# Two sequences in opposite quadrants in the block inverse of a gated delta-rule layer, with another order of the turn

**Trace summary.** One profiled execution on the slowest core, in us unless ns is written; L12 is line 12 of the kernel. 1 busy time (PEld: TensorE's weight loads), 2 busy tenths in 40 slices (PEclk: granted clock), 3 DMA queues, 4 the chain that ended last, 5 costly groups with the idle time before them and its releaser, 6 DMA issues. The chain is left out here.

```text
span 308.5 us, 8547 instructions; the slowest of 8 cores (302.1 to 308.5 us)
## 1 busy us (share of the span) xinstructions
PE 276.4 (90%) x3112; PEld 224.4 (73%) x3112; DVE 228.1 (74%) x805; ACT 187.1 (61%) x519; POOL 159.8 (52%) x364
## 2 busy tenths in 40 slices
PE   7795888799999999999998999999998598998882
PEld 6685676589768777886896688778866487887761
DVE  0389778866997898889789968997898338524783
ACT  1441393856777676779578766966775518363533
POOL 7036772878097838756773977287657700000000
PEclk9798999959999999999999999999999979999997
DMA  6338004800445072317404330711001000000001
GB/s 150 114 65 279 5 1 99 246 2 0 110 164 165 3 243 85 111 23 255 163 1 147 131 108 0 243 62 44 2 0 48 24 4 3 0 0 2 0 2 34
DMA packets 20137, 24.20 MB, mean 78 GB/s; under 512 B 1696, under 2 KB 15680, under 8 KB 20096
## 3 DMA queue, kind: packets, MB, share of 16 engines
q1 hardware_dynamic: 19504, 23.47, 24.4%
q10 hardware_dynamic: 592, 0.20, 0.3%
HBM read 23.36 MB, written 0.29 MB: 77 GB/s over the span
## 5 line engine op out<-in xcount | busy, mean ns | idle before, releaser
L1034 DVE SCALAR_TENSOR_TENSOR conv<-bank,taps_w,conv 128x254 f32<-128x254 f32 (+2 forms) x192 | 76.8, 468 | 7.8 <-ACT conv L797 7.6
L455 PE MATMUL bank<-xT,w_in 128*128 128x256 f32 x256 | 65.4, 402 | 2.8 <-issue 1.1
L455 PEld LDWEIGHTS bank<-xT,w_in 128*128 128x128 f32 x256 | 48.8, 201 | 10.6 <-issue 4.0
L373 POOL TENSOR_TENSOR own<-AT,half_of 32x256 f32<-32x256 f32 x32 | 28.5, 890 | 47.2 <-issue 39.3
L397 POOL TENSOR_TENSOR inv<-inv,prod 128x120 f32<-128x120 f32 (+14 forms) x120 | 46.3, 386 | 9.4
L394 POOL TENSOR_TENSOR prod<-rowb,inv 128x120 f32<-128x120 f32 (+14 forms) x120 | 38.7, 322 | 17.1 <-POOL inv L397 0.4
L797 ACT ACTIVATE conv<-bank,taps_w 128x256 f32<-128x256 f32 x62 | 25.8, 467 | 19.1 <-PE bank L455 19.1
L640 PE MATMUL bank<-wo,xgT 128*128 128x256 f32 x128 | 30.2, 386 | 2.8 <-ACT xgT L867 2.8
L460 PE MATMUL bank<-w_in,xT 128*128 128x512 f32 x64 | 30.2, 594 | 0.0
L640 PEld LDWEIGHTS bank<-wo,xgT 128*128 128x128 f32 x128 | 23.5, 190 | 7.4 <-ACT xgT L867 4.5
L810 ACT ACTIVATE mixed<-conv 128x512 f32<-128x512 f32 x32 | 20.0, 626 | 8.6 <-DVE conv L1034 8.0
(11 more groups left out here) (200 smaller groups left out, 531.4 us busy)
## 6 DMA issues: line engine op xcount, KB each, us to landing
w_in<-L_attn_W_qkvz SPq DMA_DIRECT2D x16, 512.0 KB, 7.3
w_in<-L_attn_W_qkvz SPq DMA_DIRECT2D x16, 256.0 KB, 5.2
wo<-L_attn_W_out SPq DMA_DIRECT2D x8, 512.0 KB, 4.2
egb<-eg_scratch SPq DMA_DIRECT2D x14, 256.0 KB, 7.6
w2s<-L_ffn_w SPq DMA_DIRECT2D x1, 704.0 KB, 5.6
w1s<-L_ffn_w SPq DMA_DIRECT2D x1, 640.0 KB, 5.4
w3s<-L_ffn_w SPq DMA_DIRECT2D x1, 640.0 KB, 4.9
x_sb<-x SPq DMA_DIRECT2D x1, 256.0 KB, 3.4
```

The lines of the kernel that those rows point to most:

```text
L373: last = pool.tensor_tensor(own[rows].rearrange("p h n t -> p h (n t)"), AT[f.par][rows, :, rows], half_of[rows].rearrange("p (a n) t -> p ...
L455: last = nc.tensor.matmul(bank[j % 2][:, i * TOK:(i + 1) * TOK], w_in[f.par][:, k, tile_of(j, i), :], xT[:, k, :], start=(k == 0), stop=(k ...
L1034: dve.scalar_tensor_tensor(out=z[:, seqs, s:T], in0=y[:, seqs, 0:T - s], scalar=taps_w[:, TAPS - 1 - s, ch:ch + 1], in1=z[:, seqs, s:T], o ...
```

**Timings so far.**

| what | us |
|---|---|
| median of 3 runs | 309.87 |
| the profiled execution | 310.28 |
| its span on the slowest core (core 4) | 308.5 |
| spans of the eight cores | 302.1 to 308.5 |
| TensorE (PE) busy | 276.4 (90%) |
| VectorE (DVE) busy | 228.1 (74%) |
| ScalarE (ACT) busy | 187.1 (61%) |
| GpSimd (POOL) busy | 159.8 (52%) |
| VectorE: convolution taps, 192 instructions | 76.8 |
| VectorE: row shuffles, 120 instructions | 17.4 |
| VectorE: scan of the decays, 7 instructions | 16.0 |
| TensorE: 64-wide products and merges, 128 passes each | 10.0 and 9.1 |
| TensorE: 32-wide products and merges, 256 passes each | 5.5 and 5.5 |
| TensorE: 16-wide products and merges, 512 passes each | 6.0 and 6.0 |
| TensorE waits for a transposed tile before the 16-wide product, 2 times | 3.5 (longest 3.1) |
| TensorE waits for X32 before the 32-wide merge, 2 times | 3.2 (longest 2.1) |
| TensorE waits for the SiLU before the key products, once | 3.6 |

**Reference program.**

```python
qkvz = x @ W_qkvz                       # q, k: 16 heads; v, z: 32 heads; 128 each
q, k, v = silu(causal_conv(q, k, v))    # 4 taps
beta, g = sigmoid(b), -exp(A_log) * softplus(a + dt_bias)
q, k = l2norm(q) * 128**-0.5, l2norm(k)
def step(S, t):                         # S: 128 x 128 for each value head
    S = S * exp(g_t)
    delta = (v_t - k_t @ S) * beta_t
    S = S + outer(k_t, delta)
    return S, q_t @ S
x = rmsnorm(o * silu(z)) * (1 + norm_w) @ W_out
```

**Patch.** For sequence 1 the rows of every unit are kept with their four quarters of 32 in reversed order (the key and value SiLU write them so, and beta, the identity and the key products follow), while the columns keep their order. So a merge of sequence 1 reads and writes other quarters of the partitions than one of sequence 0, and a pair of units shares the columns of a PSUM bank. The 16-wide product moves from bank 5 to bank 3. The order of the work changes on all four engines: the key products and key scores of the next turn come at the end of a turn, ahead of the transposed inverse; the 16-wide product comes at the end of the turn too; the first merge leads the turn; the 32-wide merge comes ahead of the output transposes; the sums over the feed-forward weights move to the middle of ScalarE's turn; and two more groups of idle matmuls are issued in the first full turn.

```diff
+        self.eyes = sb("eyes", [P, d.NB, P])
+        self.ident = self.eyes[:, 0, :]
...
+        STEP32 = ((0, 0, 1), (0, 2, 3), (1, 3, 2), (1, 1, 0))
+        TOP, LOW = slice(0, 2 * Q), slice(2 * Q, T)
+        STEP64 = ((0, TOP, LOW), (1, LOW, TOP))
...
# PE: the 32-wide product (and the 32-wide merge likewise)
-                for i in range(HB):
-                    for q in (0, 2):
-                        rows, low = slice(q * Q, (q + 1) * Q), slice((q + 1) * Q, (q + 2) * Q)
-                        last = nc.tensor.matmul(x_bank(b)[low, i * Q:(i + 1) * Q], AT[b.par][rows, i, low], T64[rows, i, 0:Q],
+                if 1 <= b.it < STEPS - 1:
+                    pe.wait_ge(xg_done, 2 * b.it)
+                for g in range(G):
+                    for seq, q, l in STEP32:
+                        rows, low, i = quarter(q), quarter(l), g * NB + seq
+                        last = nc.tensor.matmul(x_bank(b)[low, g * Q:(g + 1) * Q], AT[b.par][rows, i, low],
+                                                T64[rows, i, at_col(q):at_col(q) + Q], start=True, stop=True)
# PE: the 64-wide merge (and the 64-wide product likewise)
-                for i in range(HB):
-                    last = nc.tensor.matmul(bank[7][TOP, i * 2 * Q:(i + 1) * 2 * Q], X64[LOW, i, :], U[b.par][LOW, i, LOW],
+                for g in range(G):
+                    for seq, rows, low in STEP64:
+                        last = nc.tensor.matmul(bank[7][rows, g * 2 * Q:(g + 1) * 2 * Q], X64[low, g, :], U[b.par][low, g * NB + seq, low],
# ACT: the key and value SiLU
-                nc.scalar.activation(mixed[:, j, :], conv[:, j, :], ACT.Silu).then_inc(silu_done, 1)
+                if j == 1:
+                    nc.scalar.activation(mixed[:, j, :], conv[:, j, :], ACT.Silu).then_inc(silu_done, 1)
+                    return
+                to, src = (w[:, j, :].rearrange("p (i b t) -> p b i t", i=KH, b=NB) for w in (mixed, conv))
+                nc.scalar.activation(to[:, 0], src[:, 0], ACT.Silu)
+                to, src = (w[:, 1].rearrange("p i (q t) -> p i q t", t=Q) for w in (to, src))
+                nc.scalar.activation(to[:, :, ::-1, :], src, ACT.Silu).then_inc(silu_done, 1)
# ACT: the copies into U
+                for seq, q, l in STEP32:
+                    last = nc.scalar.activation(of_seq(U[b.par][quarter(q), :, quarter(l)], seq), pairs(bank[7][quarter(q)], Q), ACT.Copy)
...
+                for seq, rows, low in STEP64:
+                    last = nc.scalar.activation(of_seq(U[b.par][rows, :, low], seq), pairs(bank[7][rows], 2 * Q), ACT.Copy)
# DVE: X64 (X32 likewise)
-                dve.tensor_scalar(X64[2 * Q:T], units(x_bank(b)[2 * Q:T], 2 * Q), -1.0, None, ALU.mult).then_inc(xm_done, 1)
+                dve.tensor_scalar(X64[:], pairs(x_bank(b), 2 * Q), -1.0, None, ALU.mult).then_inc(xm_done, 1)
# DVE: key scores of sequence 1 in two instructions
+                    if i == 0 and kb % NB == 1:
+                        for h in range(2):
+                            last = dve.scalar_tensor_tensor(out=in_rows(to[:, h], 1), in0=decays[:, h].rearrange("p (q t) -> p q t", t=Q),
...
# PE, order of a turn after the change
+                    merge16(b); gram(f, 1); turn_queries(f); project(f, 3)
+                    x32(b); project(f, 4); merge32(b); turn_out(f, b, c)
+                    project(a, 0); out_proj(c, 0); x64(b); out_proj(c, 1)
+                    values(f); project(a, 1); merge64(b); project(a, 2); gram(a, 0)
+                    solve(b); read_out(b); x16(f); project(f, 5)
# PE, order of a turn before
-                    x16(b); gram(f, 0); gram(f, 1); merge16(b); turn_queries(f); project(f, 3); project(f, 4)
-                    x32(b); turn_out(f, b, c); out_proj(c, 0); out_proj(c, 1); merge32(b)
-                    project(a, 0); x64(b); values(f); project(a, 1); merge64(b); project(a, 2)
-                    solve(b); read_out(b); project(f, 5)
# DVE, order of a turn after the change
+                    taps(f, 2); variance(f, c); set_t16(b); spread_rows(f); set_x32(b); norm_out(f, c)
+                    scores(f, 1); set_t32(b); taps(f, 3); set_x64(b); taps(a, 0); query_eps(f)
+                    scan(a); taps(a, 1); key_norms(a); scores(a, 0); turn_inverse(f); gate_out(b); set_l16(f)
# DVE, order of a turn before
-                    set_l16(b); variance(f, c); key_norms(f); scores(f, 0); set_t16(b); norm_out(f, c)
-                    scores(f, 1); spread_rows(f); set_x32(b); taps(f, 3); set_t32(b); set_x64(b); taps(a, 0); query_eps(f)
-                    taps(a, 1); scan(a); gate_out(b); turn_inverse(f); taps(a, 2)
# ACT, order of a turn after the change
+                    set_u16(b); square_queries(f); roots(f, c); tap0(f, 3); silu(f, 2); gate(f, 0); set_u32(b)
+                    copy_out(c); tap0(a, 0); sum_weights; silu(f, 3); right_sides(f); tap0(a, 1); set_u64(b)
+                    silu(a, 0); tap0(a, 2); copy_u(b); silu(a, 1); gate(f, 1); square_out(b)
# ACT, order of a turn before
-                    set_u16(b); roots(f, c); square_queries(f); tap0(f, 3); copy_out(c); gate(f, 0); set_u32(b)
-                    silu(f, 3); tap0(a, 0); right_sides(f); tap0(a, 1); set_u64(b)
-                    silu(a, 0); tap0(a, 2); copy_u(b); silu(a, 1); square_out(b); gate(f, 1); silu(a, 2); sum_weights
```

More of the change, by code:

```diff
@@ L164, in attention @@
         L16 = sb("L16", [P, HB, Q])
-        X32 = sb("X32", [P, HB, Q])
-        X64 = sb("X64", [P, HB, 2 * Q])
+        X32 = sb("X32", [P, G, Q])
+        X64 = sb("X64", [P, G, 2 * Q])
         in_low = sb("in_low", [P, NQ])
@@ L210, in units, with pairs, of_seq, in_rows @@
             return mat[:, at:at + HB * n].rearrange("p (h n) -> p h n", n=n)
+        def pairs(mat, n):
+            return mat[:, 0:G * n].rearrange("p (g n) -> p g n", n=n)
+        def of_seq(mat, b):
+            return mat.rearrange("p (g b) t -> p b g t", b=NB)[:, b]
+        def in_rows(cols, b):
+            return cols if b == 0 else cols.rearrange("p (q t) -> p q t", t=Q)[:, ::-1, :]
+        def quarter(q):
+            return slice(q * Q, (q + 1) * Q)
+        STEP32 = ((0, 0, 1), (0, 2, 3), (1, 3, 2), (1, 1, 0))
+        TOP, LOW = slice(0, 2 * Q), slice(2 * Q, T)
+        STEP64 = ((0, TOP, LOW), (1, LOW, TOP))
+        def at_col(q):
+            return q % 2 * Q
         def out_bank(c, n):
             return bank[(2 - 2 * n) if c.it == STEPS - 2 else 6 + n]
+        def x16_bank(b):
+            return bank[1 if b.it == STEPS - 1 else 3]
         def x_bank(b):
@@ L371, in own_blocks @@
                 for q in range(NQ):
-                    rows = slice(q * Q, (q + 1) * Q)
+                    rows = quarter(q)
                     last = pool.tensor_tensor(own[rows].rearrange("p h n t -> p h (n t)"), AT[f.par][rows, :, rows],
@@ L533, in x16 @@
                         rows = slice(q * Q, (q + 1) * Q)
[L534 removed]
+                        last = nc.tensor.matmul(x16_bank(b)[rows, i * BASE:(i + 1) * BASE], AT[b.par][rows, i, rows], T16[rows, i, 0:BASE],
                                                 start=True, stop=True)
@@ L566, in merge32 @@
                 pe.wait_ge(u0_set, b.it + 1)
                 pe.wait_ge(xm_done, XM * b.it + 2)
-                for i in range(HB):
-                    for q in (0, 2):
-                        rows, low = slice(q * Q, (q + 1) * Q), slice((q + 1) * Q, (q + 2) * Q)
-                        last = nc.tensor.matmul(bank[7][rows, i * Q:(i + 1) * Q], X32[low, i, :], U[b.par][low, i, low],
+                for g in range(G):
+                    for seq, q, l in STEP32:
+                        rows, low, i = quarter(q), quarter(l), g * NB + seq
+                        last = nc.tensor.matmul(bank[7][rows, g * Q:(g + 1) * Q], X32[low, g, :], U[b.par][low, i, low],
@@ L572, in merge32 @@
                                                 start=True, stop=True)
                 last.then_inc(u_done, 1)
-            TOP, LOW = slice(0, 2 * Q), slice(2 * Q, T)
             def x64(b):
                 pe.wait_ge(t1_set, b.it + 1)
-                for i in range(HB):
-                    last = nc.tensor.matmul(x_bank(b)[LOW, i * 2 * Q:(i + 1) * 2 * Q], AT[b.par][TOP, i, LOW], T64[TOP, i, :],
-                                            start=True, stop=True)
+                for g in range(G):
+                    for seq, rows, low in STEP64:
+                        i = g * NB + seq
+                        last = nc.tensor.matmul(x_bank(b)[low, g * 2 * Q:(g + 1) * 2 * Q], AT[b.par][rows, i, low], T64[rows, i, :],
+                                                start=True, stop=True)
@@ L588, in merge64 @@
                 pe.wait_ge(u1_set, b.it + 1)
-                for i in range(HB):
-                    last = nc.tensor.matmul(bank[7][TOP, i * 2 * Q:(i + 1) * 2 * Q], X64[LOW, i, :], U[b.par][LOW, i, LOW],
-                                            start=True, stop=True)
+                if 1 <= b.it < STEPS - 1:
```

(94 more changed lines are left out.)

62 lines of the change are left out of this document (31 added, 31 removed).

**After the run.** New time over old: 1.0474, so slower.

The changed kernel takes 325.03 us, the median of 4 runs (324.54 to 325.43); beside it the kernel before took 310.07. The ratio is 1.0474, with a 95% interval of 1.0420 to 1.0528: 4.7% slower. The prediction was 302.8 us with a range to 308.5.

The account below looks back on a forecast made before the run. TensorE was taken to bound the steady turns: 1.5 us saved less 0.6 to 0.9 waiting, net 0.7 to 0.9 over eight turns, 6 to 7 us; isolated waits 1 us more, half lost at the start: 302.8 us, range 297.5 to 308.5.

Parts of the forecast that it names:

- the sum of TensorE's new waits: Before the output transposes in each turn: 0.6 to 0.9 us of waiting, set against 1.5 us saved.
- The saving on TensorE: In the merges: the 64-wide pair saves about 0.5 us each, the 32-wide pair 0.25 each, together 1.5 us a turn.
- The added work: Split copies and SiLUs on ScalarE, busy 61% of the span: 1.1 us more a turn, off TensorE.
- The wait for the scaling: Before the output transposes: scaling (1.22 us) now follows row shuffles and X32, so TensorE waits 0.6 to 0.9 us a turn.
- The start: Filling of the pipeline: the longer start costs half of the 1 us hoped for from the isolated waits.
- isolated waits: TensorE's waits for transposed tiles and X32 (3.5 and 3.2 us) may partly go, 1 us more gained.
- The strongest way to end slower: Key scores ahead of transposed inverse and output gate make VectorE pace setter; 0.5 us net wait a turn, 314 us; slower: 0.10.
- TensorE bounds the kernel: In steady turns of 28.24 us TensorE waits little, so a turn shortens by what leaves it, unless a new wait eats it.

**Why the prediction was wrong.**

The change made the kernel 4.7% slower, 325.03 us against 310.07. The main cause is the new order of the work: it leaves TensorE, which sets the pace, waiting 3.6 us in every steady turn, and 3.8 us once at the start, for work of ScalarE and VectorE. With three small edits of the order and of one bank, and the pairing untouched, the same kernel took 305.47 us, a ratio of 0.9861 to the kernel before in place of 1.0474. The term of the prediction that failed is the sum of TensorE's new waits: 0.6 to 0.9 us a turn was set against 1.5 us saved, and 3.6 came, 1.0 of it forecast and 2.6 put at nothing. Point by point:

- **The saving on TensorE was right.** Some 1.5 us a turn was expected from running the merges of both sequences in opposite quadrants. The 64-wide product went from 1.14 to 0.68 us and the 32-wide from 0.69 to 0.45; two of each make 1.4 us a turn. TensorE's work in a turn, forecast as 26.5 us, is 26.5.
- **The added work was right in size and wrong in what it means.** ScalarE was expected to get 1.1 us more a turn, and to have room, being busy 61% of the span. It got about that (a SiLU of 626 ns became one of 417 and one of 401, the copies of the 32-wide merge went from two of 373 to four of 264). But the busy share says nothing about when an engine is free. Here lies the largest miss: the order of ScalarE's turn was read as a list of work, and one harmful swap in it was passed over. The new order puts the second gate (the SiLU of z, which needs the last projection) ahead of the eight squares, whose input is ready. So ScalarE idles 3.54 us for that projection, the copies of the first merge start 2.2 us after the merge has ended, and TensorE waits 1.66 us before the 32-wide product. With the squares alone put back ahead of the gate, the turn fell from 30.31 to 28.54 us where the clock stayed up, and the ratio from 1.0474 to 1.0185, some 9 us.
- **A wait for a PSUM bank was missed.** The 32-wide merge now comes ahead of the output transposes, and both use bank 7, so the second half of the transposes waits until ScalarE has copied the merge out, 0.94 us a turn. The change shows it in one line, where the wait for ScalarE's first copies (u0_set) became one for the second (u1_set). With these transposes in another bank, and their wait changed to that bank's, the turn was 29.14 us and the ratio 1.0193, again some 9 us. In its trace five steady turns are 9.1 us shorter together, 5.9 by the wait and the rest because the clock no longer fell in two of them.
- **The wait for the scaling was forecast,** 0.6 to 0.9 us a turn before the output transposes, behind the row shuffles and X32. It is 1.0 us, and it stayed at that in every run on the new order.
- **The start was taken as a small gain and was a loss.** The prediction hoped for 1 us less of isolated waits and gave half of it up for the longer start. In the first turn the key scores of the next step now run ahead of the transposed inverse: the inverse is ready at 47.2 us and is transposed at 51.5, and TensorE waits 3.8 us. The second 16-wide product starts 4.5 us later than before on the slowest core; what the two added groups of idle matmuls cost in that turn was not run. With the old sequence in that turn alone the ratio was 1.0308, some 5 us less. The strongest way to end slower named this sequence, but for the steady turns, as VectorE setting the pace; in those the transposed inverse ends at 145.83 us, just as TensorE ends the matmuls ahead of the 16-wide product (it starts at 145.88), and VectorE is busy 71% of the span. It put the time at 314 us, and that the kernel did get slower does not make its mechanism right.
- **"TensorE bounds the kernel" was only half of it.** In the old order a loop through GpSimd takes as long as the turn: key scores, own blocks, inversion, transposed inverse, 16-wide product, next key scores. In the kernel before it left TensorE 0.24 us: the tile was ready at 135.11 us and used at 135.35. With the pairing alone in the old order the kernel took 315.09 us (ratio 1.0108); most of its steady turns stayed at 28.2 to 29.0 us, and in two that follow each other TensorE waited 0.9 and 1.2 us for the transposed inverse instead of working. With beta spread (1.90 us) moved out of that loop it took 305.71 (0.9872) with turns of 27.42. So the pairing needs a change of order to pay. The order chosen frees the loop, by taking the key scores ahead of the inverse (with its three losses mended the turn is 27.67 us), and loses more by its waits.

The pieces make the whole. On the slowest cores, the second 16-wide product starts 4.5 us later than before (83.58 against 79.11). The five turns behind it take 154.9 us against 142.2: the turn is 26.5 us of TensorE's work and 3.8 idle, 30.3, where before it was 27.6 and 0.6, and two turns at 32.0 us come on top. From there to the 16-wide merge of the last step it is 2.4 us less than before. Together that merge starts 14.8 us later (266.89 against 252.11), just what the span gained.

What stays open is why the pairing in the old order is 1.1% slower than the kernel before and not level with it. Its loop is a little longer, as the key scores are split and the own blocks take 4.17 us in place of 4.05. More of it lies in waits named "issue", 6.2 us on its slowest core, against 2.2 at most before: on six of the eight cores one turn takes 30.0 to 33.9 us and holds such a wait, and the two others have spans of 304.0 and 303.5 us, no longer than the kernel before. What holds TensorE in these waits was not found.

**What to carry to other kernels.**

When the order of an in-order engine changes, ask of each instruction not only how long it takes but what it waits for, and which work that is ready stands behind it; one gate ahead of eight squares cost some 9 us on an engine that was busy 59% of the time. When a stage moves ahead of another that shares its PSUM bank, its copy-out joins the path of the other. And before counting what leaves the busiest engine, close the loops through the others: here one through GpSimd, at half load, was as long as the turn and took the whole gain in the old order.

**What the runs showed of the hardware.**

TensorE's granted clock fell for a few microseconds with no wait over 1.7 us ahead of it: in the changed kernel it was 0.55 from 98.00 to 101.40 us, behind waits of 1.66, 1.01 and 0.93, and one projection took 3.40 us instead of 1.89. It hit two of five steady turns on each of the eight cores and passed the others, which have the same waits. With the third wait removed and the first two kept, it hit none of these five turns on any core. With the first cut to 0.18 us and the third to 0.65 it hit three of five on the slowest core, and the mean granted clock was lower, 0.946 to 0.961. So the worth of one removed wait is uncertain by a few microseconds. The 16-wide products, spread over four quadrants, issue 64 passes from 115.57 to 116.23 us, about 10 ns each.
